# In each second product, the first pair's second turn, convolution products and masks move one half product later

## The chip, the cores and the metric

One core of a Trainium2 chip runs the whole program. The metric is the device time of one execution in microseconds (us). Before the change the median of three executions is 2022.82 us (2015.66 to 2027.95). The profiled execution, from which every row below comes, took 2020.65 us, and its span (first to last instruction) is 2018.8 us.

## The reference

The input x has 64 batches of 64 channels of length 1024. What is computed, cut to what matters:

```
u      = x masked by each batch's length
y      = causal convolution of u with one long kernel per channel, plus D * u, masked again
logits = y @ gate_w ;  r = sum of the two largest logits of each token
h      = relu(y @ up_w) ** 2
shared = h @ down_w
routed = ((y @ fc1_w @ expert_w) * r) @ fc2_w
out    = x + layernorm(shared + routed) * gamma + beta
```

## The kernel before

Two channels of all 64 batches make 128 rows, one *pair* t; there are 32 pairs, and four pairs make a *block* B (eight blocks). Per block there are a first product (y times the up and routed weights, `two_units`, L1503; in block 0 `first_unit`, L1480) and a second product (the squared result times the down weights, `half_product`, L1544). Both work on float16 high and low parts and save multiplications with a seven-product scheme, so additions stand on VectorE before and after. The weights are split and summed once, parked in DRAM, and streamed through a ring of four groups for every block from the SyncE queue (`load_weights`, L942).

A second product is 28 *half products* h = 0 to 27, each 15 matmuls of 128x512 (L1569). While block B's second product runs, TensorE also prepares block B + 1's four pairs, m = 0 to 3, six half products apiece. For pair t of the next block TensorE does, each step behind a half product (main loop, L1599 to L1609):

- `turn(t, 0)` and `turn(t, 1)` (L1412): eight transposes each, of x's high and low part, into the one bank `turn_bank`. Both use the same bank, so the second waits until ScalarE has copied the first out (`u_copy(t, 0)`, L1110, instruction L1116).
- `convolve(t, 0)` and `convolve(t, 1)` (L1428): 24 matmuls each against the pair's Toeplitz slab, both into `wide_bank`; the second waits for VectorE's masked copy of the first (`mask_hid(t, 0)`, L1632, instruction L1641). The slab comes by `next_slab` (L1134), issued from ScalarE's queue.
- `energy(t)` (L1445): eight matmuls over ScalarE's squares (`square(t)`, L1118, instruction L1125), which need `mask_hid(t, 1)`.

The other engines run lists of their own in the same count h, `down_phase` for ScalarE (L1291) and VectorE (L1876), and they wait only on semaphores; an engine's list is strictly in order. What stands in them around a pair:

- ScalarE: `hop_high(B, 4, 1)` (L1253, instructions L1270; the last conversion of the second product's operands, which waits for VectorE's sums `hop_sums`, L1776) stands ahead of `u_copy(t, 0)` of the first pair. Then `down_copy` (L1281), `u_copy(t, 1)`, `x_high(t + 1)` (L1101, L1107), `square(t)`, `next_slab(t + 1)`, `load_x(t + 2)` (L1127, DMAs at L114), and after the energy `op_high(t)` (L1140).
- VectorE: `scale_x(t + 1)` (L1619; its first instruction L1622 waits until GpSimd has masked that pair's x), `x_low(t + 1)` (L1626, L1628), the two `mask_hid`, then `down_take` (L1861) and `norm_hid(t)` (L1644). `x_low` stands ahead of `mask_hid(t, 0)`.
- GpSimd: for each pair `mask_x(t + 1)` (L1046, L1049), which waits for the load, then `op_low_pair(t)` (L1057, L1054).

Of the kernel before, what the change touches and what calls it, by code (L numbers as in the profile page):

```python
# [716 lines left out]
def main(nc, arena, k_dram, wst, x, up_w, down_w, fc2_w, ln_gamma, ln_beta, out,  # L717
         x_mask, mask, id16, ones16, ones32, gate, pair_scale, scales, rho, tau, amax, slab_in):
    s_up, s_w1, s_gate, s_down, s_fc2, s_q, s_aux, s_c, s_route, s_theta = (scales[:, k:k + 1] for k in range(10))
    with ExitStack() as ctx:  # L720
# [165 lines left out]
        def late_unit(h):  # L886

            return EARLY + (h - 6) // 5 if h >= 6 and (h - 6) % 5 == 0 and h <= 26 else None


        LATE_LOADS = {17: 5, 20: 6, 22: 7, 24: 8, 27: 9}

        @block.sync
        def _(sp):
            def store_split(u):
# [201 lines left out]
        def _(act):  # L1097
# [3 lines left out]
            def x_high(t):  # L1101
                buf = x_buf(t)[0]
                act.wait_ge(tau_ready, t)
                act.wait_ge(x_turned, 2 * t)
                if t >= 4 and t % 4 == 0:
                    act.wait_ge(r_mul, 3 * (t // 4))
                act.activation(backwards(arena, 0), buf.rearrange("p (k m) -> p k m", k=KT), ACT.Copy,  # L1107
                               scale=tau[:, t % 2:t % 2 + 1]).then_inc(x_hi, 1)

            def u_copy(t, k):  # L1110
                act.wait_ge(x_turned, 2 * t + k + 1)
                if k == 0:
                    act.wait_ge(convolved, 2 * t)
                    if t == 4:
                        act.wait_ge(four_lo, UNITS)
                act.activation(uT[:, k, :, :], turned(t, k), ACT.Copy).then_inc(u_ready, 1)  # L1116

            def square(t):  # L1118
                act.wait_ge(masked, 2 * t + 2)
                if t % 4 >= 2:  # L1120
                    if t < 4:
                        act.wait_ge(summed, t - 1)
                    else:
                        act.wait_ge(op_loS, t // 2 * 2 - 4)
                act.activation(squares[t % 2], q_half(t), ACT.Square).then_inc(squared, 1)  # L1125

            def load_x(t):  # L1127
                if t >= 4:
                    act.wait_ge(x_lo, t - 1)
                elif t == 3:  # L1130
                    act.wait_ge(x_lo, 1)
                load_x_pair(act, x, x_buf(t)[0], t, x_buf(t)[1])

            def next_slab(t):  # L1134
                act.wait_ge(convolved, 2 * t)
                if t == 4:
                    act.wait_ge(four_lo, UNITS)
                load_slab(act, k_dram, slab, t, slab_in)

            def op_high(t):  # L1140
                B, g = t // 4, t // 2 % 2
                cols = slice(g * P, g * P + P)
                act.wait_ge(normed, t + 1)
                if t % 4 == 0 and B:
                    if B == 1:
                        act.wait_ge(u0_prod, 2 * UNITS)
                    else:
                        act.wait_ge(u_prod, 70 * (B - 1))
                    act.wait_ge(gate_done, B)
                if t % 2 == 0:  # L1150
                    act.activation(ops[:, 1:3, 0, :, cols], Q[:, 2:4, :, :], ACT.Copy).then_inc(op_hiX, 1)  # L1151
                elif t < 4:
                    act.activation(ops[:, 3, 0, :, cols], Q[:, 0, :, :], ACT.Copy)
                    act.activation(ops[:, 0, 0, :, cols], Q[:, 1, :, :], ACT.Copy).then_inc(op_hiY, 1)
                else:
                    act.activation(ops[:, 0, 0, :, cols], Q[:, 1, :, :], ACT.Copy).then_inc(op_hiY, 1)
                    for k in range(2):
                        act.wait_ge(op_sums, t // 2 * 2 - 4 + k + 1)
                        act.activation(ops[:, 3 + 2 * k:5 + 2 * k, 0, :, cols], Q[:, 4 + 2 * k:6 + 2 * k, :, :],
                                       ACT.Copy).then_inc(op_hiS, 1)  # L1160
# [120 lines left out]
            def down_copy(B, g, i):  # L1281
                act.wait_ge(d_half, 28 * B + 4 * i + 2 * g + 2)
                dst = rows[:, g, 1, 0:512] if i == 0 else rows[:, g, 0, 0:512]
                if B:
                    act.wait_ge(out_stored[2 * g + (1 if i == 0 else 0)], 32 * B)
                else:
                    for k in range(2):
                        act.wait_ge(three_stored[k], 32 * 5)
                act.activation(dst, bank[g], ACT.Copy).then_inc(d_act, 1)

            def down_phase(B):  # L1291
                for h in range(GROUPS + 1):
                    if h in (2, 4):
                        down_copy(B, h // 2 - 1, 0)
                    if h in (14, 16):
                        down_copy(B, h // 2 - 7, 3)
                    if B + 1 < BLOCKS:
                        m, r = divmod(h, 6)
                        t = 4 * B + 4 + m
                        if m < 4:  # L1300
                            if r == 1:
                                u_copy(t, 0)
                            if r == 2:
                                u_copy(t, 1)
                                if m < 3:
                                    x_high(t + 1)
                            if r == 4:
                                square(t)
                                if m < 3:
                                    next_slab(t + 1)  # L1310
                                if m < 2:
                                    load_x(t + 2)
                        if r == 0 and m:
                            op_high(t - 1)
                    if B == 0 and late_unit(h - 1) is not None:
                        sum_high(late_unit(h - 1))
# [94 lines left out]
        def _(pe):  # L1411
# [174 lines left out]
            for B in range(BLOCKS):  # L1586
                if B == 0:
                    for u in range(UNITS):
                        first_unit(u)
                        if u == 0:  # L1590
                            gate_logits(0)
                        if u == 1:
                            route_rows(0)
                else:
                    for p in range(UNITS // 2):
                        two_units(B, p)
                        if p == 0:
                            gate_logits(B)
                for h in range(GROUPS):  # L1599
                    half_product(B, h)  # L1600
                    if B + 1 < BLOCKS and h < 24:
                        m, r = divmod(h, 6)
                        t = 4 * B + 4 + m
                        if r < 2:
                            turn(t, r)
                        elif r < 4:
                            convolve(t, r - 2)
                        elif r == 5:
                            energy(t)  # L1609

        @block.vector
        def _(dve):
# [263 lines left out]
            def down_phase(B):  # L1876
                for h in range(GROUPS + 1):
                    for g in range(2):
                        for k, done in enumerate((6, 10, 18, 22, 26)):
                            if h == done + 2 * g:  # L1880
                                down_take(B, g, k)
                    if B + 1 < BLOCKS:
                        m, r = divmod(h, 6)
                        t = 4 * B + 4 + m
                        if m < 4:
                            if r == 1 and m < 3:
                                scale_x(t + 1)
                            if r == 3:
                                if m < 3:
                                    x_low(t + 1)  # L1890
                                mask_hid(t, 0)
                            if r == 4:
                                mask_hid(t, 1)
                        if r == 0 and m:
                            norm_hid(t - 1)
                            if m % 2 == 0:
                                op_sum(t - 1)
                            norm_eps(t - 1)
                            if m % 2 == 0:
                                op_low(t - 1)  # L1900
                    if B == 0 and late_unit(h - 1) is not None:
                        sum_low(late_unit(h - 1))
                    if B == 0 and late_unit(h) is not None:
                        sum_diffs(late_unit(h))
# [130 lines left out]
```

## Time and profile before

| | us |
|---|---|
| median of three executions | 2022.82 |
| profiled execution | 2020.65 |
| its span | 2018.8 |
| TensorE matmuls busy | 1821.4 (90% of the span) |
| VectorE busy | 1223.4 (61%) |
| ScalarE busy | 693.4 (34%) |
| GpSimd busy | 275.9 (14%) |

Busy time of TensorE counts a matmul until its modelled end; matmuls overlap, so a group of 15 that starts every 3.24 us is shown with 3.40 us, and a gap that the profile gives behind a group is 0.16 us shorter than the step in the starts. The time from the start of one group to the start of the next is what counts. In the timelines a row's brackets hold the engine's idle time before it and what ended it.

### The profile page before, as it was taken

How to read it: one execution, taken by the hardware profiler on the slowest of the kernel's cores; microseconds unless marked ns; L12 is line 12 of the kernel's file. 1: busy time of each engine (PE TensorE's matmuls, PEld its weight loads, DVE VectorE, ACT ScalarE, POOL GpSimd, SP SyncE). 2: the span in 40 equal slices, each digit the busy share in tenths (PEclk: the TensorE clock that was granted, in tenths of full speed). 3: DMA queues.
4: the chain of work that ended last, by engine and by line, in shares of the span. 5: the costliest groups of instructions: out<-in, count | busy, mean ns of one | idle time of the engine just before them, and what ended most of it. 6: DMA issues, size and time to landing. Idle time of an engine off the chain costs nothing. (4 is left out here: it accounts for less than half of the span.)

```text
span 2018.8 us, 31726 instructions
## 1 busy us (share of the span) xinstructions
PE 1821.4 (90%) x13418; PEld 1232.1 (61%) x13418; DVE 1223.4 (61%) x2015; ACT 693.4 (34%) x822; POOL 275.9 (14%) x218
## 2 busy tenths in 40 slices
PE   7558867899999998999999999999999999999991
PEld 3436853448855785558755785568655885578640
DVE  7697977656843585437833695448843684358404
ACT  4453654223522244213522243214421253224301
POOL 0021000100311121110211121110211031111101
PEclk9778988999999999999999999999999999999996
DMA  9646679777766566656765677557664676646642
GB/s 285 213 163 218 220 233 304 242 263 285 236 210 203 204 237 226 200 176 235 230 200 183 231 243 236 177 191 244 227 196 174 227 239 214 208 183 226 249 157 73
DMA packets 121054, 437.13 MB, mean 217 GB/s; under 512 B 13776, under 2 KB 40464, under 8 KB 94032
## 3 DMA queue, kind: packets, MB, share of 16 engines
q1 hardware_dynamic: 95840, 385.45, 55.2%
q10 hardware_dynamic: 24944, 49.52, 10.0%
q8 instruction: 106, 1.74, 0.4%
q14 instruction: 36, 0.29, 0.0%
q0 software_dynamic: 128, 0.13, 0.0%
HBM read 381.29 MB, written 53.77 MB: 216 GB/s over the span
## 5 line engine op out<-in xcount | busy, mean ns | idle before, releaser
L1569 PE MATMUL banks<-arena 128*128 128x512 f16 x3360 | 757.7, 382 | 28.0 <-DMA arena<-weight_stream 28.0
L1537 PE MATMUL banks<-arena 128*128 128x256 f16 x5880 | 651.0, 273 | 22.7 <-DVE arena L1758 20.0
L1537 PEld LDWEIGHTS banks<-arena 128*128 128x128 f16 x5880 | 573.5, 98 | 97.7 <-DVE arena L1758 16.8
L1569 PEld LDWEIGHTS banks<-arena 128*128 128x128 f16 x3360 | 323.3, 98 | 396.5 <-DMA arena<-weight_stream 28.6
L1075 POOL TENSOR_TENSOR arena<-arena 128x256 f32<-128x256 f32 x128 | 137.7, 1106 | 677.8 <-DMA arena<-in_x 655.2
L1871 DVE TENSOR_TENSOR arena<-banks,arena 128x512 f32<-128x512 f32 x80 | 55.2, 690 | 285.3 <-PE banks L1569 285.3
L1802 DVE TENSOR_TENSOR arena<-arena 128x768 f16<-128x768 f32 (+1 forms) x160 | 194.0, 1253 | 15.3 <-ACT arena L1270 8.3
L1758 DVE TENSOR_TENSOR arena<-banks,arena 128x512 f32<-128x512 f32 x175 | 120.7, 690 | 97.9 <-PE banks L1537 92.5
L1440 PE MATMUL wide_bank<-arena 128*128 128x512 f16 (+7 forms) x1344 | 173.8, 286 | 2.3 <-ACT arena L1116 2.1
L1440 PEld LDWEIGHTS wide_bank<-arena 128*128 128x128 f16 x1344 | 117.8, 98 | 70.3 <-ACT arena L1116 2.6
L1054 POOL TENSOR_TENSOR arena<-arena 128x512 f16<-128x512 f32 (+1 forms) x34 | 57.3, 1688 | 683.1 <-ACT arena L1151 337.9
L1641 DVE SCALAR_TENSOR_TENSOR arena<-wide_bank,mask 128x512 f32<-128x512 f32 x56 | 38.7, 690 | 157.9 <-PE wide_bank L1440 157.9
L1498 PE MATMUL banks<-arena 128*128 128x256 f16 x960 | 111.4, 281 | 12.5 <-DVE arena L1691 9.3
L1049 POOL TENSOR_TENSOR arena<-arena,x_mask 128x1024 f32<-128x1024 f32 x31 | 73.3, 2367 | 306.3 <-DMA arena<-in_x 306.3
L1498 PEld LDWEIGHTS banks<-arena 128*128 128x128 f16 x960 | 96.4, 101 | 27.0 <-DVE arena L1691 9.6
L1617 DVE TENSOR_TENSOR arena<-arena 128x512 f32<-128x512 f32 x114 | 86.0, 754 | 37.0 <-ACT arena L1251 34.5
L1274 ACT ACTIVATE ln<-ln 128x1 f32<-128x1 f32 x32 | 6.5, 203 | 272.4 <-DVE ln L1840 272.4
L1125 ACT ACTIVATE arena<-arena 128x1024 bf16<-128x1024 f32 x32 | 33.8, 1055 | 191.4 <-DVE arena L1641 191.4
L1270 ACT ACTIVATE arena<-arena 128x1024 f16<-128x1024 f32 x80 | 79.8, 1047 | 26.6 <-DVE arena L1793 26.6
L1695 DVE SCALAR_TENSOR_TENSOR arena<-arena,scales 128x2048 f16<-128x2048 f32 (+2 forms) x40 | 67.9, 1726 | 34.0 <-ACT arena L1188 24.6
L1116 ACT ACTIVATE arena<-turn_bank 128x1024 f16<-128x1024 f16 x56 | 57.1, 1019 | 39.9 <-PE turn_bank L1425 37.2
L1266 ACT ACTIVATE arena<-arena 128x768 f16<-128x768 f32 x80 | 62.7, 831 | 19.8 <-DVE arena L1770 9.0
(228 smaller groups left out, 1503.4 us busy)
## 6 DMA issues: line engine op xcount, KB each, us to landing
arena<-weight_stream SPq DMA_DIRECT2D x210, 1280.0 KB, 6.1
arena<-k_padded ACTq DMA_DIRECT2D x64, 512.0 KB, 6.1
arena<-in_x SPq DMA_DIRECT2D x68, 256.0 KB, 5.1
arena<-in_L_ffn_down_w SPq DMA_DIRECT2D x16, 1024.0 KB, 6.8
out<-arena SPq DMA_DIRECT2D x64, 256.0 KB, 3.5
arena<-in_x ACTq DMA_DIRECT2D x60, 256.0 KB, 7.1
weight_stream<-arena SPq DMA_DIRECT2D x30, 512.0 KB, 3.6
arena<-in_L_ffn_up_w SPq DMA_DIRECT2D x26, 512.0 KB, 7.4
```

Source lines behind the costliest of these rows:

```text
L1049: pool.tensor_tensor(buf, buf, x_mask[:, :], ALU.mult).then_inc(x_masked, 1)
L1075: pool.tensor_tensor(xr[:, cols], xr[:, cols], beta[:, cols], ALU.add).then_inc(xb_done, 1)
L1266: act.activation(hops[:, u + s, 0:3, 0, :], Hq[:, s, 1:4, :], ACT.Copy).then_inc(hop_hi, 1)
L1270: act.activation(hops[:, u + s, 3:7, 0, :], Hq[:, s, 4:8, :], ACT.Copy).then_inc(hop_hi, 1)
L1440: ins = pe.matmul(o[:, d:KT, :], slab[:, j, ks, d * P:d * P + P], uT[:, ku, 0:KT - d, j * B_:j * B_ + B_], start=(d == ks == ku == 0), sto ...
L1498: ins = pe.matmul(acc, wt[:, 2 * n + q, a, k, :], ops[:, o, m, k, :], start=(q == k == j == 0), stop=(q == 1 and k == 3 and j == 2), skip_ ...
L1537: ins = pe.matmul(o, wt[:, a, k, :], ops[:, A_OP[i], m, k, :], start=(i < 3 and k == j == 0), stop=(k == 3 and j == 2), skip_group_check=True)
L1569: ins = pe.matmul(o, hops[:, u, A_OP[i], a, g * P:g * P + P], wt[:, m, :], start=(i < 3 and u == n == 0), stop=(u == UNITS - 1 and n == 2) ...
L1617: link(dve.tensor_tensor(o, a, b, op))
L1695: return dve.scalar_tensor_tensor(out=stage[:, :, 1, :], in0=raw, scalar=scale, in1=stage[:, :, 0, :], op0=ALU.mult, op1=ALU.subtract)
L1758: dve.tensor_tensor(Hq[:, :, dst, :], two_banks(b), Hq[:, :, src, :], ALU.add).then_inc(u_ev, 1)
L1802: ins = dve.tensor_tensor(hops[:, u + s, lo:hi, 1, :], Hq[:, s, lo + 1:hi + 1, :], hops[:, u + s, lo:hi, 0, :], ALU.subtract)
```

## The change

The step index r that places a pair's work behind the half products h = 6m + r is no longer h mod 6 for the first pair (m = 0): behind h = 1 nothing is done, and steps 1 to 4 (second turn, first convolution product, second convolution product, and the copies, masks, square and loads that go with them) stand at h = 2 to 5. Steps that are bound to h mod 6 stay: the first turn, the first copy, `scale_x`, the energy at h = 5, and what follows at h = 6. The other three pairs keep their places.

```diff
+        def conv_step(h):
+            m, r = divmod(h, 6)
+            return m, ((0, None, 1, 2, 3, 4)[r] if m == 0 else r)
...
 ScalarE, down_phase
-                        m, r = divmod(h, 6)
+                        m, r = conv_step(h)
-                            if r == 1:
+                            if h % 6 == 1:
                                 u_copy(t, 0)
                             if r == 2:
                                 u_copy(t, 1)
                                 ...
-                        if r == 0 and m:
+                        if h % 6 == 0 and m:
                             op_high(t - 1)
...
 TensorE
-                        m, r = divmod(h, 6)
+                        m, r = conv_step(h)
-                        if r < 2:
+                        if r in (0, 1):
                             turn(t, r)
-                        elif r < 4:
+                        elif r in (2, 3):
                             convolve(t, r - 2)
-                        elif r == 5:
+                        if h % 6 == 5:
                             energy(t)
...
 VectorE, down_phase
-                        m, r = divmod(h, 6)
+                        m, r = conv_step(h)
-                            if r == 1 and m < 3:
+                            if h % 6 == 1 and m < 3:
                                 scale_x(t + 1)
                             if r == 3:
                                 ...
-                        if r == 0 and m:
+                        if h % 6 == 0 and m:
                             norm_hid(t - 1)
```

## Rows read from the trace of the kernel before

**Rows 1.** The page, first part: busy time, share of the span and instructions of each engine.

```profile
PE 1821.4 (90%) x13418; PEld 1232.1 (61%) x13418; DVE 1223.4 (61%) x2015; ACT 693.4 (34%) x822; POOL 275.9 (14%) x218
```

**Rows 2.** Waits, whole span: who waited for whom, total us, times, longest us.

```profile
PE turn_bank L1425 <- ACT arena L1116: 28.4, 13, 4.6
```

**Rows 3.** Chain that ended last, block 5's second product: start us, us, what.

```profile
1449.70 0.60 DVE arena L1791
...
1451.90 1.04 ACT arena L1270
1452.94 0.92 ACT arena L1116
```

**Rows 4.** Timeline of PE, block 1's second product: start, us, instructions, idle before.

```profile
553.03 3.40 PE L1569 MATMUL banks<-arena 128*128 128x512 f16 x15
556.27 0.61 PE L1425 MATMUL turn_bank<-id,arena 128*128 128x128 f16 x8
556.72 3.40 PE L1569 MATMUL banks<-arena 128*128 128x512 f16 x15
562.61 0.62 PE L1425 MATMUL turn_bank<-id,arena 128*128 128x128 f16 x8 [2.49 <-ACT arena L1116]
...
572.48 3.10 PE L1440 MATMUL wide_bank<-arena 128*128 128x512 f16 x24
575.42 6.64 PE L1569 MATMUL banks<-arena 128*128 128x512 f16 x30
...
582.34 3.40 PE L1569 MATMUL banks<-arena 128*128 128x512 f16 x15
...
617.38 0.62 PE L1425 MATMUL turn_bank<-id,arena 128*128 128x128 f16 x8 [1.31 <-ACT arena L1116]
```

**Rows 5.** Timeline of PE, the same turn in blocks 0, 2 and 3.

```profile
326.29 1.03 PE L1425 MATMUL turn_bank<-id,arena 128*128 128x128 f16 x8 [3.09 <-ACT arena L1116]
...
786.39 1.04 PE L1425 MATMUL turn_bank<-id,arena 128*128 128x128 f16 x8 [4.61 <-ACT arena L1116]
787.22 4.65 PE L1569 MATMUL banks<-arena 128*128 128x512 f16 x15
...
1009.76 0.62 PE L1425 MATMUL turn_bank<-id,arena 128*128 128x128 f16 x8 [2.77 <-ACT arena L1116]
```

**Rows 6.** Stretch of block 2 by windows: busy of each engine, PEclk, DMA, GB/s.

```profile
786.00:792.00 6.00, 5.61 (x25) 2.81 (x26) 4.14 (x8) 2.99 (x4) 0.00 (x0) 0.72 0.15 61
```

**Rows 7.** Timeline of ACT and its DMA queue, block 1's second product.

```profile
561.55 1.00 ACT L1116 ACTIVATE arena<-turn_bank 128x1024 f16<-128x1024 f16 x1
...
576.35 1.06 ACT L1125 ACTIVATE arena<-arena 128x1024 bf16<-128x1024 f32 x1 [3.07 <-DVE arena L1641]
...
577.86 1.54 ACTq L114 DMA_DIRECT2D arena<-in_x  x2
...
603.92 1.98 ACTq L114 DMA_DIRECT2D arena<-in_x  x2
```

**Rows 8.** Timeline of DVE, blocks 1 and 2.

```profile
575.62 0.69 DVE L1641 SCALAR_TENSOR_TENSOR arena<-wide_bank,mask 128x512 f32<-128x512 f32 x1 [5.34 <-PE wide_bank L1440]
...
590.51 1.22 DVE L1622 TENSOR_REDUCE amax<-arena 128x1 f32<-128x1024 f32 x1 [4.96 <-POOL arena L1049]
...
593.90 1.28 DVE L1628 SCALAR_TENSOR_TENSOR arena<-arena,tau 128x1024 f16<-128x1024 f32 x1 [0.58 <-ACT arena L1107]
...
780.17 2.61 DVE L1791 TENSOR_TENSOR arena<-arena 128x512 f32<-128x512 f32 x1
```

**Rows 9.** Timeline of POOL, blocks 1 and 2.

```profile
588.28 2.13 POOL L1049 TENSOR_TENSOR arena<-arena,x_mask 128x1024 f32<-128x1024 f32 x1
...
617.74 2.49 POOL L1049 TENSOR_TENSOR arena<-arena,x_mask 128x1024 f32<-128x1024 f32 x1 [4.17 <-DMA arena<-in_x]
...
779.71 2.52 POOL L1049 TENSOR_TENSOR arena<-arena,x_mask 128x1024 f32<-128x1024 f32 x1 [13.14 <-DMA arena<-in_x]
```

**Rows 10.** DMA issues, 577 to 579.5 us: KB each, median us from issue to landing.

```profile
arena<-in_x ACTq DMA_DIRECT2D x2, 256.0 KB, 6.9
```

## The prediction

> **What bounds the kernel now.** I read the page's busy shares first: TensorE's matmuls fill 90% of the span, no other engine more than 61% [rows 1]. So the question is where TensorE waits, and the list of waits answers it. Inside the second products one name stands far ahead: the turn (L1425) waiting for ScalarE's copy (L1116), 28.4 us in 13 waits [rows 2]. The timeline of TensorE splits these. In block 1 the first pair's second turn comes 2.49 us late and the third pair's 1.31 us late [rows 4]. The first-pair wait is there in all seven second products that prepare a next block: 3.09, 4.61 and 2.77 us in blocks 0, 2 and 3 [rows 5], and in blocks 4, 5 and 6 the row of block 1 repeats with 2.49, 2.56 and 2.49. These seven make 20.5 us; six third-pair waits of 1.31 make the other 7.9.
>
> The chain of waits says why the first pair is late: VectorE's sums for the last operands, ScalarE's conversion of them (1.04), and then the copy out of the turn's bank (0.92), which stands behind that conversion in ScalarE's list [rows 3]. In block 1 the copy runs from 561.55 and ends at 562.55 [rows 7], and the second turn starts at 562.61 [rows 4]. TensorE is late for work that another engine cannot bring sooner.
>
> **The change, part by part.** First, the lists. On ScalarE, VectorE, GpSimd and SyncE, put h = 0 to 6 of the first pair side by side before and after: nothing that moves from h = 1 to 4 passes anything else, because `down_copy` at h = 2 and 4 keeps its side, `scale_x` stays at h = 1, and the first `down_take`, the norm and block 0's late sums come at h = 6. The instructions stand in the same order; no queue of those four is reordered, and no DMA passes another on its queue. Only TensorE's order changes. With H for a half product, T, C and E for turn, convolution and energy:
>
> before: H0 T0 H1 T1 H2 C0 H3 C1 H4 H5 E H6
> after: H0 T0 H1 H2 T1 H3 C0 H4 C1 H5 E H6
>
> Nothing is added or removed; each of T1, C0, C1 steps behind one half product, and H2 comes in front of T1. So the price is only a matter of waits. The starts of block 1 give the steps [rows 4]: a half product 3.24 (553.03 to 556.27), a turn 0.45 (556.27 to 556.72), a convolution 2.94 (572.48 to 575.42).
>
> *T1.* H1 starts at 556.72, H2 at 559.96, and T1 could start at 563.20. The copy allows 562.61. The wait is gone, with 0.59 to spare. Without a wait T1 would have started at 559.96 before, so 2.65 us are saved: the gap of 2.49 and the 0.16 by which the modelled end of a half product overlaps what follows.
>
> *C0.* It needs the second copy, about 1.0 after T1; H3 (3.24) covers it.
>
> *C1.* It needs the masked copy of C0's result, 0.69 [rows 8]; H4 (3.24) covers it, as H3 did.
>
> *E.* Here one half product of cover goes, from two to one. C1 ends at 575.42 [rows 4], the mask runs at 575.62 for 0.69 [rows 8], the square at 576.35 for 1.06 [rows 7]: 1.99 after C1. H5 covers 3.24, so 1.2 us are left. If that cover were gone too, the cost would be 2.0 per block.
>
> *H6.* After the change, H3 starts at 563.65, C0 at 566.89, H4 at 569.83, C1 at 573.07, H5 at 576.01, E at 579.25, H6 at 579.70. Before, H6 started at 582.34 [rows 4]: 2.64 earlier, the whole wait. Later pairs keep their spacing to E, and the third-pair wait of 1.31 stays, since its chain begins at TensorE's own E of the second pair.
>
> *The loads.* One thing is tied to C1 and is late relative to TensorE: the square, the slab load and the load of the third pair's x. That x load was issued at 577.86, 2.44 after C1's end [rows 7]. Now C1 ends at 576.01 and the load goes out at 578.45: 0.6 later on the clock, while its user comes 2.64 earlier. What is late next would be this chain: landing, GpSimd's mask, `scale_x`, ScalarE's high part, `x_low`, and behind `x_low` in VectorE's list the second pair's `mask_hid`, for which that pair's second convolution waits. Counting back: that convolution was due 16.8 after H6's start, at 599.1 (four half products, two turns, a convolution: 4 x 3.24 + 2 x 0.45 + 2.94), now at 596.5. Mask 0.69 and `x_low` 1.28 come before it, so `x_low` may start at 594.4; from `scale_x` to `x_low` it took 3.39 (590.51 to 593.90) [rows 8], from GpSimd's mask to `scale_x` 2.23 (588.28 to 590.51) [rows 8, 9]. The x has to have landed by about 588.8, 10.3 us after its first issue. Its median from issue to landing was 6.9 [rows 10], and GpSimd found it landed: its row at 588.28 has no wait for a DMA [rows 9]. That is the low end, a cost of nothing. The high end is the same load one pair later: issued at 603.92 [rows 7], masked as it landed at 617.74 [rows 9], 13.8 us. The difference is what runs beside it. A ring load is released there by H10, which ends 1.4 us after the x load's issue (599.1 + 2.94 + 3.24 = 605.3 against 603.92); for our load the ring load released by H6 came 7.7 us after it, and will come 4.5 us after it (585.58 against 577.86, then 582.94 against 578.45). By then most of slab and x have moved, so I take a landing about 8.5 us after issue, near the low row, and a cost of nothing; ends 0 and 3.5 us per block, and nothing below, since TensorE waits for this load nowhere now.
>
> Here a rule speaks against the change. The Trainium skill, "DMA: Bandwidth & Descriptors", section "Issuing engines are not separate DMA queues", says that transfers started by different engines end up on the same 16 DMA engines and interleave. The 6.9 beside a late ring load and the 13.8 beside an early one agree with it; taken to the full it makes the first rival.
>
> **The sum.** Blocks 1, 4 and 6: 2.65 each, 7.95. Block 5: 2.72. Block 3: 2.77 + 0.16 = 2.93. Block 2: there VectorE's L1791 took 2.61 instead of 0.60 [rows 3, 8] beside GpSimd's mask at 779.71 [rows 9], so the copy came later and the wait was 4.77; H2 covers 3.24 of it and 1.5 stays. After that long wait the granted clock was 0.72 of full over 786 to 792 [rows 6]; the turn took 1.04 instead of 0.62 and the half product 4.65 instead of 3.40 [rows 4, 5], some 1.6 us, which a wait of 1.5 should not bring (the waits of 2.5 did not). Together 4.84. Block 0: at most 3.25; its clock is low anyway and its own weight loads wait later, so I take 2.8, with ends 0 and 3.25. Sum: 21.2 us. Against the profiled execution's 2020.65 that gives 1999.4. The median is 2.2 above that execution; carried over it would be 2001.6. I say 2000.5.
>
> **The rivals.**
>
> 1. *The third pair's x comes late.* If it lands as the load one pair later does, 13.8 us after issue, it is 3.5 past its limit, and the second pair's second convolution waits 3.5 in each of seven blocks: 24.5 against 21.2, or 2024. For it: the shared engines, and the ring load 3.2 us nearer. Against: the ring load still comes 4.5 us after the issue, not 1.4, and the ring loads that before ran into the slab's start now go out earlier, behind H2 and H3. Half of it would be 2012.
>
> 2. *Slower: the same wait, and the clock falls behind it.* Place: second pair's second convolution. In block 2 a wait of 4.6 us was followed by a stretch at 0.72 that cost 1.6 [rows 5, 6]. If a late x makes a wait long enough for that in every block, the price is 3.5 + 1.6 = 5.1 per block, 35.7 in all, less 21.2: 2035. It decides from a landing 10.3 us after issue, and is slower than before from 2.65 + 0.4 us past that. Against: waits of 2.5 and 2.8 us in five blocks left the turn at 0.62 [rows 4, 5].
>
> 3. *The change does not do what it says.* The margin at T1 is 0.59 us. If ScalarE's list were late by as much as in block 2 everywhere, 1.5 would stay in every block, but each block would still give 3.24; so this costs time only against an undisturbed execution: 1.5 in six more blocks, 2009.5.
>
> **How the numbers follow.** Forecast 0.70; rival 1 whole or in part 0.15; rival 2 0.07; rival 3 0.08. The three executions of before span 6 us to either side, and about 0.5% (10 us) is what a measurement of this kernel can tell from no change. The forecast's own range is 1993 to 2008. The range that should hold 8 in 10 goes down to 1993 and up to 2018, into the partial cases of rivals 1 and 3. Faster by over 0.5%: 0.70, half of rival 3 and a third of rival 1, together 0.79. Slower: 0.07 and a little of rival 1, 0.08. The rest, 0.13, is within 0.5%.
>
> **What would show it.** In the changed kernel's timeline of TensorE, in each of seven blocks, two half products stand before the first pair's second turn, and that turn has no wait on L1116 (block 2's kind aside). Waits of L1425 on L1116 fall from 13 to about 6, 28.4 us to about 8. From H0 to H6 a block takes 26.7 instead of 29.3. No wait stands before L1452 or before the second pair's second convolution on L1641. GpSimd's mask of the third pair's x starts without a long wait for in_x. The prediction is wrong if that mask waits and L1440 waits behind it, or if the wait returns before the energy.

## The result and the profile after

The changed kernel takes 1996.62 us (median of six executions, 1993.91 to 1998.66); the kernel before, in the same comparison, 2025.11 (2015.66 to 2029.30). The ratio is 0.9868, 95% interval 0.9848 to 0.9887: 26.7 us less, between 23 and 31. The forecast was 2000.5 and faster; the direction and the mechanism hold, and the saving came out some 5 us larger than the 21.2 of the sum. The profiled execution of the changed kernel spans 1995.3 us, 23.5 less than the one of before.

The page's busy shares of the changed kernel, to be read against [rows 1]; TensorE's work is the same 13418 matmuls:

```profile
PE 1816.0 (91%) x13418; PEld 1230.5 (62%) x13418; DVE 1215.3 (61%) x2015; ACT 692.3 (35%) x822; POOL 275.9 (14%) x218
```

The waits of the changed kernel (lines moved by seven: the turn is L1432, the copy L1123, the convolution L1447, the masked copy L1648). [rows 2] had 28.4 us in 13 waits of the turn:

```profile
DVE amax L1629 <- POOL arena L1056: 68.5, 17, 9.0
...
PE turn_bank L1432 <- ACT arena L1123: 7.9, 6, 1.3
...
PE wide_bank L1447 <- DVE arena L1648: 0.7, 1, 0.7
```

Six waits of 1.3 are left, the third pair's. The last row is new, a single wait of the convolution for a masked copy. The first row says where it comes from, and block 4 below shows it; before, that row was

```profile
DVE amax L1622 <- POOL arena L1049: 44.1, 13, 5.0
```

TensorE in block 1, against [rows 4]:

```profile
548.10 3.40 PE L1576 MATMUL banks<-arena 128*128 128x512 f16 x15
551.34 0.61 PE L1432 MATMUL turn_bank<-id,arena 128*128 128x128 f16 x8
551.78 6.64 PE L1576 MATMUL banks<-arena 128*128 128x512 f16 x30
558.26 0.61 PE L1432 MATMUL turn_bank<-id,arena 128*128 128x128 f16 x8
...
571.06 3.40 PE L1576 MATMUL banks<-arena 128*128 128x512 f16 x15
574.30 0.61 PE L1459 MATMUL turn_bank<-arena,ones 128*128 128x128 bf16 x8
574.75 3.40 PE L1576 MATMUL banks<-arena 128*128 128x512 f16 x15
```

Two half products stand ahead of the second turn, no bracket behind it, none at the energy (L1459). From H0 (548.10) to H6 (574.75) are 26.65 us; before they were 29.31 (553.03 to 582.34).

The same two steps for all blocks, from the starts of the half products in each trace (us; "before" three times, the second and third from executions told of below):

```
H0 to H6 in block        0      1      2      3      4      5      6
before                 38.27  29.31  33.05  29.59  29.31  29.38  29.30
before, second         38.16  29.31  29.37  31.14  31.08  31.05  29.31
before, third          40.79  30.99  29.71  31.01  29.31  30.96  29.39
changed                34.96  26.64  26.64  26.64  26.65  26.64  26.65
changed, second        35.84  26.64  26.68  26.64  26.64  26.64  26.64
H6 to H12
before                 28.90  26.64  26.64  26.64  26.64  26.64  26.64
changed                27.09  26.68  26.64  26.64  27.51  26.64  26.64
```

Of the 23.5 us, blocks 1 to 6 give 20.1 from H0 to H6 (6 x 26.64 against 179.94); block 4 gives 0.9 back from H6 to H12; block 0 gives 4.0 over its whole second product (H0 to H24 124.9 instead of 129.0); the rest is 0.3 from the start-up and the first products, which vary by a us or two between any two executions.

Block 4 of the changed kernel, ScalarE's queue, GpSimd, VectorE, TensorE: the only new wait in blocks 1 to 6:

```profile
1230.30 1.60 ACTq L114 DMA_DIRECT2D arena<-in_x  x2
```

```profile
1242.12 2.13 POOL L1056 TENSOR_TENSOR arena<-arena,x_mask 128x1024 f32<-128x1024 f32 x1 [4.02 <-DMA arena<-in_x]
```

```profile
1244.36 1.22 DVE L1629 TENSOR_REDUCE amax<-arena 128x1 f32<-128x1024 f32 x1 [9.02 <-POOL arena L1056]
```

```profile
1249.78 3.10 PE L1447 MATMUL wide_bank<-arena 128*128 128x512 f16 x24 [0.71 <-DVE arena L1648]
```

This is the first rival's chain, link by link: the third pair's x lands 11.8 us after its issue, GpSimd has waited 4.0 for it, VectorE 9.0 for GpSimd, and the second pair's second convolution starts 0.71 late.

### The profile page after: what moved, and what is told of

The parts are those of the page before. It is cut to its first block and busy times, and to the rows that moved or that the text cites. A ratio compares the mean times of both kernels' runs of the same rounds, so it can differ in the third digit from the quotient of the medians.

```text
span 1995.3 us, 31726 instructions
## 1 busy us (share of the span) xinstructions
PE 1816.0 (91%) x13418; PEld 1230.5 (62%) x13418; DVE 1215.3 (61%) x2015; ACT 692.3 (35%) x822; POOL 275.9 (14%) x218
## 5 line engine op out<-in xcount | busy, mean ns | idle before, releaser
L1576 PE MATMUL banks<-arena 128*128 128x512 f16 x3360 | 754.9, 381 | 29.8 <-DMA arena<-weight_stream 29.8
L1809 DVE TENSOR_TENSOR arena<-arena 128x768 f16<-128x768 f32 (+1 forms) x160 | 188.9, 1222 | 15.3 <-ACT arena L1277 8.3
L1447 PE MATMUL wide_bank<-arena 128*128 128x512 f16 (+7 forms) x1344 | 173.8, 286 | 2.3 <-issue 1.3
L1447 PEld LDWEIGHTS wide_bank<-arena 128*128 128x128 f16 x1344 | 117.7, 98 | 70.7 <-issue 3.3
L1648 DVE SCALAR_TENSOR_TENSOR arena<-wide_bank,mask 128x512 f32<-128x512 f32 x56 | 38.6, 690 | 152.3 <-PE wide_bank L1447 152.3
L1629 DVE TENSOR_REDUCE amax<-arena 128x1 f32<-128x1024 f32 x31 | 37.7, 1215 | 68.5 <-POOL arena L1056 68.5
L1123 ACT ACTIVATE arena<-turn_bank 128x1024 f16<-128x1024 f16 x56 | 57.0, 1018 | 42.0 <-PE turn_bank L1432 39.2
```

What stands on the lines that cost most here:

```text
L1447: ins = pe.matmul(o[:, d:KT, :], slab[:, j, ks, d * P:d * P + P], uT[:, ku, 0:KT - d, j * B_:j * B_ + B_], start=(d == ks == ku == 0), sto ...
L1576: ins = pe.matmul(o, hops[:, u, A_OP[i], a, g * P:g * P + P], wt[:, m, :], start=(i < 3 and u == n == 0), stop=(u == UNITS - 1 and n == 2) ...
L1809: ins = dve.tensor_tensor(hops[:, u + s, lo:hi, 1, :], Hq[:, s, lo + 1:hi + 1, :], hops[:, u + s, lo:hi, 0, :], ALU.subtract)
```

## The experiments

**The changed kernel again, and before again.** No edit.

> The changed kernel once more, on the chip of the next three. Theory: the wait of the first pair's second turn is gone in every execution; 1993 to 1999 us, no wait of the turn on the copy in the first pair of any block, 1.31 us in the third pair of six blocks. Rival (part of the gain was chance in the profiled execution): waits of 1 us and more before the second pair's second convolution in several blocks, and over 2000 us.

1995.99 us, ratio 0.9871 (0.9857 to 0.9885). The table's fifth row: no wait in the first pair; the second pair's second convolution is late by at most 0.2 (H6 to H12: 26.81 in block 1, 26.84 in block 5, 26.64 or 26.65 in the others). So block 4's 0.9 is not that block's: it is what is left when x lands late, here or there.

> The kernel before once more, for the spread of its executions. Theory: the wait of the first pair's second turn is 2.5 to 2.6 us in most blocks and over 4 us in those blocks where GpSimd's mask of the second pair's x falls on VectorE's sums for the last operands; how many such blocks there are differs between executions and makes their spread: here 0 to 3 of them. Rival: the waits are the same in every execution, and the spread comes from the start-up or the first products.

2024.27 us. The waits were 2.49 to 2.86 in blocks 1 to 6, none over 4; the theory of this run was wrong. Yet blocks 3, 4 and 5 took 31.1 from H0 to H6 and the others 29.3. Block 3 in this execution:

```profile
1008.93 1.03 PE L1425 MATMUL turn_bank<-id,arena 128*128 128x128 f16 x8 [2.86 <-ACT arena L1116]
1009.76 4.50 PE L1569 MATMUL banks<-arena 128*128 128x512 f16 x15
```

and the granted clock over the second turn and what follows, block 1 and block 3 (PEclk is the third figure from the end):

```profile
560.00:572.00 12.00, 9.51 (x58) 4.83 (x57) 7.51 (x13) 5.96 (x8) 2.85 (x1) 1.00 0.87 280
...
1003.00:1015.00 12.00, 9.14 (x43) 4.25 (x41) 9.20 (x14) 5.84 (x7) 2.21 (x1) 0.86 0.74 255
```

Behind the wait the turn took 1.03 instead of 0.62 and the half product 4.50 instead of 3.40, as in block 2 of the first trace [rows 5, 6]: for a few us the clock is at the lower of its two levels (1.2 instead of 2.4 GHz). A wait of 2.5 to 2.9 us, like those that left the clock alone, can bring that. Less the wait itself, the stretch from H0 to H6 is 1.5 to 1.7 longer in these three blocks.

> The kernel before a third time, for the clock behind the waits. Theory: of the six waits of 2.5 us and more in blocks 1 to 6 some, 1 to 4, have a granted clock below 1 behind them, and each of these blocks takes 1.7 to 1.8 us longer from H0 to H6 than the 29.3 of the others. Rival: all six take 29.3 to 29.6.

2025.19 us. Three of the six blocks (1, 3 and 5: 31.0) against 29.3 to 29.7. Over the three executions of before, 7 of 18 such waits had the fall behind them, one of them the 4.6 us wait; it cost 1.4 to 1.7 each time.

**Fill the wait with work nobody reads.** In the kernel before:

```diff
                     half_product(B, h)
                     if B + 1 < BLOCKS and h < 24:
                         ...
+                        if h == 1:
+                            pe.wait_ge(route_read, t // 4)
+                            for n in range(12):
+                                pe.matmul(wide_bank[:, :], hops[:, 0, A_OP[0], 0, 0:P],
+                                          ring[:, group_slot(GROUPS * B + 14), 0:512], start=True, stop=True,
+                                          skip_group_check=True)
                         if r < 2:
                             turn(t, r)
```

> The kernel before with 12 more matmuls of 128x512 behind the second half product, ahead of the first pair's second turn, whose results nothing reads: TensorE works through the 2.6 us that it waited, and the turn comes when it came. Theory (part of what the wait cost is the clock: behind some of these waits, blocks 3 to 5 of the second execution of before, the granted clock fell and the stretch from H0 to H6 took 31.1 instead of 29.3): no block takes more than 29.4 from H0 to H6 unless the sums came late, and the time falls by 2 to 6 us though the work grows: 2016 to 2021 us, with a smaller spread than before's. Rival (only the waiting itself costs): no change or slower by some us, 2022 to 2028.

2017.30 us against 2022.31, ratio 0.9971 (0.9960 to 0.9983): 84 matmuls more, and faster by some 5 us. The spread, which was to shrink, is nearly the same (8.5 us against 9.9). Block 3, where the filler (L1607) takes the place of the wait:

```profile
1004.64 2.75 PE L1607 MATMUL wide_bank<-arena 128*128 128x512 f16 x12
1007.71 0.62 PE L1425 MATMUL turn_bank<-id,arena 128*128 128x128 f16 x8 [0.31 <-ACT arena L1116]
1008.17 3.40 PE L1569 MATMUL banks<-arena 128*128 128x512 f16 x15
```

```profile
1003.00:1015.00 12.00, 11.69 (x72) 5.96 (x71) 8.38 (x13) 5.57 (x6) 2.13 (x1) 1.00 0.80 284
```

The turn comes as late as before, the clock stays, and H0 to H6 takes 29.31 to 29.72 in all six blocks. So the wait cost its length and, in about two blocks of an execution, 1.4 to 1.7 of clock behind it.

**Only ScalarE's copy earlier.** In the kernel before, TensorE untouched, blocks 1 to 6:

```diff
                 one_quarter(B, 4, 0, 5)
+                if B + 1 < BLOCKS:
+                    u_copy(4 * B + 4, 0)
                 hop_high(B, 4, 1)
                 down_phase(B)
...
-                            if r == 1:
+                            if r == 1 and (m or B == 0):
                                 u_copy(t, 0)
```

> The kernel before, TensorE's order as it was; only in blocks 1 to 6 ScalarE copies the first pair's first turn out ahead of the last conversion of the operands instead of behind it. Theory (the wait was the copy's place behind that conversion, which itself waits for VectorE's sums): the waits of the first pair go in these six blocks, 2.65 to 2.93 us each, 16 us, and 2 to 5 more from blocks where the sums came late; the third pair keeps 1.31; block 0 keeps its 3: 2000 to 2006 us. Rival (half a product of cover is needed whatever ScalarE does): the waits stay, 2015 to 2028 us.

2008.31 us, ratio 0.9918 (0.9893 to 0.9943), slower than the expected 2000 to 2006. The wait at the turn is gone in all six blocks without any step of TensorE moving: its cause was the copy's place behind the conversion. But the convolution now waits. Block 1, TensorE and VectorE:

```profile
562.95 0.61 PE L1427 MATMUL turn_bank<-id,arena 128*128 128x128 f16 x8
...
573.60 1.70 PE L1442 MATMUL wide_bank<-arena 128*128 128x512 f16 x8 [0.62 <-DVE arena L1643]
```

```profile
571.56 1.28 DVE L1630 SCALAR_TENSOR_TENSOR arena<-arena,tau 128x1024 f16<-128x1024 f32 x1 [1.22 <-ACT arena L1107]
572.77 0.68 DVE L1643 SCALAR_TENSOR_TENSOR arena<-wide_bank,mask 128x512 f32<-128x512 f32 x1
```

In five blocks the second convolution waits 0.62 to 0.99 for the first's masked copy, which stands in VectorE's list directly behind `scale_x` and `x_low` (L1630), and these come only after VectorE's last work on the operands (in block 2 the first convolution waits 1.33 for the second copy). H0 to H6 is 27.4 to 28.2 here, 26.64 in the changed kernel: a second limit lay 2 us behind the first, and the half product of delay covers both. Block 0, which this version leaves as it was, took 40.64 in this execution.

**The copies first, for both late pairs.** As above, and for the third pair `u_copy` ahead of the last two conversions of `op_high` (`early` is that pair, and its copy is left out at its old place):

```diff
...
                     act.activation(ops[:, 0, 0, :, cols], Q[:, 1, :, :], ACT.Copy).then_inc(op_hiY, 1)
+                    if early is not None:
+                        u_copy(early, 0)
                     for k in range(2):
                         act.wait_ge(op_sums, t // 2 * 2 - 4 + k + 1)
...
```

> The kernel before, with TensorE's order as it was; in blocks 1 to 6 ScalarE copies the first turn's bank ahead of the conversion that it stood behind, for the first pair ahead of the last conversion of the operands, for the third ahead of the last two conversions of op_high. Theory (the wait was the copy's place in ScalarE's list): both waits go without any step of TensorE moving: 2.65 and 1.47 us in six blocks, 24.7 us, plus some 3 us of block 2's kind, and block 0 keeps its wait: 1992 to 1997 us on an execution of 2020.65, and no wait of GpSimd for the third pair's x. Rival (the gain of the change came from TensorE's new order itself, or the conversion behind the copy then makes the second product wait): waits before H4 or H5, and over 2010 us.

1997.57 us, ratio 0.9875 (0.9859 to 0.9891), half a us above the expected range. H12 to H18 falls from 28.12 to 26.64 in all six blocks; H0 to H6 keeps the second limit (27.4 to 27.6, block 2 26.64). It equals the changed kernel: what it gains at the third pair it loses at the second limit and in block 0, whose wait it keeps.

**Only the turn moved.** In the changed kernel, TensorE's part:

```diff
                         if r in (0, 1):
                             turn(t, r)
-                        elif r in (2, 3):
+                        if m == 0 and h in (2, 3):
+                            convolve(t, h - 2)
+                        elif m and r in (2, 3):
                             convolve(t, r - 2)
```

> The changed kernel, but only the second turn is moved; both convolution products of the first pair stand where they stood, the first directly behind the second turn. Theory (each moved step needs its own half product of cover): the first convolution waits for the second copy, 1.02 us and the signals around it, some 1.3 us in each of seven blocks, 9 us; 2004 to 2008 us. The x load of the third pair goes out 2 us earlier, so no wait before the second pair's second convolution. Rival (the second turn alone carries the gain): 1994 to 1999 us.

2010.66 us, ratio 0.9933 (0.9909 to 0.9957), slower than the changed kernel by 14.7 in the medians and 12.5 in the ratios, more than the 9 expected. Block 1, then block 0:

```profile
568.08 0.61 PE L1432 MATMUL turn_bank<-id,arena 128*128 128x128 f16 x8
569.81 3.11 PE L1447 MATMUL wide_bank<-arena 128*128 128x512 f16 x24 [1.12 <-ACT arena L1123]
```

```profile
332.50 5.54 PE L1447 MATMUL wide_bank<-arena 128*128 128x512 f16 x24 [4.19 <-issue]
```

The convolution waits 1.12 for the second copy in each of blocks 1 to 6 (H0 to H6 27.93, 1.29 more than the changed kernel, as expected). The rest is block 0: there the convolution now comes 4.19 too early, the bracket names no releaser, and the first half of the slab was asked for at 325.6 and landed at 332.4. The convolution itself then took 5.54 instead of 3.10, at a granted clock of 0.55 (332.5 to 338); H0 to H6 is 40.4 instead of 35 to 36. So the first convolution needed a half product of its own. The second convolution's was not taken away by itself here: what it covers is seen in the kernel with only the copy earlier.

**One step too far.** In the changed kernel the second convolution goes behind H5, directly ahead of the energy:

```diff
-                        elif r in (2, 3):
+                        elif m and r in (2, 3) or h == 3:
                             convolve(t, r - 2)
+                        elif h == 5:
+                            convolve(t, 1)
```

> The changed kernel with the first pair's second convolution one half product later still, behind H5 and directly ahead of the energy. Theory: with its cover gone the energy waits for mask and square, 2.0 us in seven blocks; and the third pair's x, asked for 3.24 us nearer to its use where only 0 to 1 us were left, makes the second pair's second convolution wait 2 to 4 us. Together 4 to 6 us a block, 28 to 42 in all: 2024 to 2038 us. Rival (x is not the limit): only the energy's 14 us, 2010 us.

2020.52 us, ratio 0.9985 (0.9965 to 1.0004): just under the expected 2024 to 2038, and all of the gain lost. Block 4:

```profile
1246.76 0.62 PE L1459 MATMUL turn_bank<-arena,ones 128*128 128x128 bf16 x8 [1.88 <-ACT arena L1132]
...
1265.72 3.10 PE L1447 MATMUL wide_bank<-arena 128*128 128x512 f16 x24 [1.56 <-DVE arena L1650]
```

The energy waits 1.88 in every block (H0 to H6 28.69, 2.05 more than the changed kernel; 2.0 was the term). The second pair's second convolution waits in five of six blocks, 0.2 to 1.6, not 2 to 4: the energy's own wait moves the user of x back by 2.0, so x is only 1.2 nearer. That was overlooked in the expectation.

**The x load ahead of the slab.** In the changed kernel, first pair:

```diff
+                                if m == 0:
+                                    load_x(t + 2)
                                 if m < 3:
                                     next_slab(t + 1)
-                                if m < 2:
+                                if m == 1:
                                     load_x(t + 2)
```

> The changed kernel with the first pair's load of x issued ahead of the slab load instead of behind it. Theory (the x load's landing has become the next limit, and block 4's 0.71 us wait before the second pair's second convolution is its excess): x lands some 2 us earlier, GpSimd's mask of the third pair's x no longer waits for it, the wait in block 4 does not occur, and the time falls by 0 to 2 us against the changed kernel. Rival (the x load does not matter, block 4's wait has another cause): such a wait stays. Second rival: the slab now lands late, waits before the second pair's first convolution, slower by several us.

1996.86 us, ratio 0.9872 (0.9859 to 0.9886), the changed kernel's time. From issue to landing in block 4, first the changed kernel, then this one (the row gives the median of the load's two halves; from the first issue to the last landing it is 11.8 and 4.7):

```profile
arena<-in_x ACTq DMA_DIRECT2D x2, 256.0 KB, 9.3
```

```profile
arena<-in_x ACTq DMA_DIRECT2D x2, 256.0 KB, 3.8
```

```profile
1240.88 2.13 POOL L1056 TENSOR_TENSOR arena<-arena,x_mask 128x1024 f32<-128x1024 f32 x1
```

As in this row of block 4, GpSimd no longer waits for the third pair's x in any block, and H6 to H12 is 26.64 in all of blocks 1 to 6. The 0.9 that it takes away is as much as block 0 may lose (H6 to H12 30.6 there, 27.1 and 28.2 in the two executions of the changed kernel); whether that is the slab coming later was not tried.

**The third pair too.** In the changed kernel, one line:

```diff
-            return m, ((0, None, 1, 2, 3, 4)[r] if m == 0 else r)
+            return m, ((0, None, 1, 2, 3, 4)[r] if m in (0, 2) else r)
```

> The changed kernel with the same later steps for the third pair too. Theory (half a product of cover takes the place of the wait, whatever pair it is): the 1.31 waits of blocks 1 to 6 go, 1.31 + 0.16 each, 8.8 us in six blocks, nothing else comes, since the third pair issues no load of x: 1987 to 1989 us. Rival (the time comes back at the energy or at the fourth pair's slab, which is then asked for 3.24 us nearer to its use): waits before the energy or the fourth pair's first convolution, 1996 us or more.

1991.51 us, ratio 0.9839 (0.9826 to 0.9853), slower than the expected 1987 to 1989. H12 to H18 falls from 28.12 to 26.64 in all six blocks, 8.9 us, and no wait comes in its place there; the medians differ by 4.5, the ratios by 6.5. Part of the difference stands in block 2 of the profiled execution: TensorE, VectorE, GpSimd:

```profile
782.94 0.62 PE L1432 MATMUL turn_bank<-id,arena 128*128 128x128 f16 x8 [1.30 <-ACT arena L1123]
```

```profile
776.72 2.61 DVE L1798 TENSOR_TENSOR arena<-arena 128x512 f32<-128x512 f32 x1
```

```profile
776.54 2.24 POOL L1056 TENSOR_TENSOR arena<-arena,x_mask 128x1024 f32<-128x1024 f32 x1 [13.35 <-DMA arena<-in_x]
```

This is block 2's kind [rows 8, 9]: GpSimd's mask runs from 776.54, VectorE's sum takes 2.61, and 1.5 us of the wait stay behind the half product, as the prediction had it, without a fall of the clock. A late x costs 0.9 in block 4 (H6 to H12 27.57), and block 0 takes 27.45 from H18 to H24 instead of 26.64, a cost that was not followed up.

**Both.** The third pair later too, and the x load first in blocks 1 to 6 (block 0 as in the changed kernel):

```diff
-            return m, ((0, None, 1, 2, 3, 4)[r] if m == 0 else r)
+            return m, ((0, None, 1, 2, 3, 4)[r] if m in (0, 2) else r)
...
+                                if m == 0 and B:
+                                    load_x(t + 2)
                                 if m < 3:
                                     next_slab(t + 1)
-                                if m < 2:
+                                if m == 1 or m == 0 and B == 0:
                                     load_x(t + 2)
```

> The changed kernel with the later steps for the third pair too, and in blocks 1 to 6 the first pair's load of x ahead of the slab load. Theory (the third pair's wait is worth 1.48 in six blocks, and the early x takes away the wait of block 4, 0.9): 8.9 + 0.9 less than the changed kernel's 1996, 1986 to 1991 us, and no TensorE wait over 0.2 us in blocks 1 to 6 of the second products, unless the sums came late. Rival (part of it comes back, as the changed kernel with the third pair alone gained 4.5 of 8.9 by the medians): 1991 to 1994.

1987.90 us, ratio 0.9827 (0.9807 to 0.9846), the fastest version here. All of H0 to H6, H6 to H12 and H12 to H18 take 26.64 in blocks 1 to 6, which is what the half products, turns, convolutions and energy add up to: in these stretches no wait of TensorE is left.

## Why the prediction was right, and where its sizes were off

*What bounds.* One name does not stand far ahead inside the second products, as the prediction read it. The list of waits before also has

```profile
PE banks L1569 <- DMA arena<-weight_stream: 28.0, 3, 19.2
```

three waits for weights in block 0's second product, as long in sum as the 28.4 of the turn. The change leaves them (29.8 after), so the reading cost the forecast nothing. Nor was TensorE late for work that another engine could not bring sooner: moving ScalarE's copy alone took the wait away.

*The lists.* Only TensorE's order was to change. The instruction lists bear that out: ScalarE's, VectorE's, GpSimd's and SyncE's are the same, line for line; TensorE's differs in the seven second products alone.

*T1, C0, C1, E.* The times came out as worked out: H6 was to come 26.7 after H0; it comes 26.64. The covers of C0 and E are shown by taking them away: 1.29 a block for C0, 2.05 for E. One cover was not seen: C1's half product also covers VectorE's chain from the last sums through `x_low`. The prediction took C1's only need as 0.69 of mask; with the turn on time and no delay, C1 waits up to 1.0.

*The loads.* The place was right and the landing mis-sized. The prediction put it about 8.5 us after issue, with 10.3 as the limit. From the first issue to the last landing the profiled changed kernel has 8.2 to 11.8 in blocks 1 to 6, 10.3 in the mean; before it was 7.1 to 9.1 by the same reading (7.7 in block 1, where the 6.9 of the prediction is the median of the load's two halves). The limit was nearer to 11, since the load goes out 24.8 after H0 and not 25.4 as worked out; in the two executions H6 to H12 grows by 0.2 at landings of 11.1 and by 0.9 at 11.8. GpSimd's mask, which was to start without a long wait, waits 1.3 to 4.0. Of the first rival's 3.5 per block, TensorE saw 0 to 0.9. By the prediction's own sign of being wrong, that mask waiting and the convolution behind it, it failed in block 4 of the first trace.

What made the landing late is not the nearer ring load, as far as the traces go. The Trainium skill, "DMA: Bandwidth & Descriptors", section "Issuing engines are not separate DMA queues", which the prediction weighed for this, says that transfers started by different engines run on the same 16 DMA engines and interleave. The loads one pair later agree with it: they took 11.7 to 14.8 with a ring load issued at most 1.6 behind them (blocks 1 to 6 of all thirteen traces). But the third pair's x landed soonest where the ring load was nearest among the changed kernel's blocks: in block 3, 8.2 and 8.0 in its two executions, with the ring load 4.4 and 4.6 behind. What goes with the landing is the step between the issues of the slab's second half and of x. In the eleven traces with the slab first, blocks 1 to 6, the 27 loads issued 0.5 behind the slab took 9.2 to 11.8, six of them with the ring load as far off as 8.5; the 39 issued 1.0 or more behind it took 7.1 to 9.1. The change moved most blocks from the second kind to the first. Whether the step is the cause, and what sets it, was not tried.

*The sum.* The forecast's 21.2 is below the interval of what was measured (23 to 31). Two terms were too small. One is the clock. The prediction counted 1.6 for block 2 alone and said that waits of 2.5 do not bring the fall. In the first trace they did not; in two more executions of before they did so in six blocks of twelve, at 1.4 to 1.7 each: 3.8 an execution in the mean of the three, 2.2 more than was counted. With the wait filled by work the time fell by about 5 us. So the first trace, one with few such falls, made the wait look cheaper than it is over many executions. The changed kernel has none in blocks 1 to 6 in either trace. The other is block 0, taken at 2.8 and held to give at most 3.25. From H0 to H24 it took 129.0, 128.8 and 134.5 in the three executions of before, 124.9 and 127.0 in the two of the changed kernel: 4.8 less in the mean, with more spread than the other blocks, and not taken apart further. In the mean of these five traces blocks 1 to 6 give 21.0 from H0 to H6 (18.4 was predicted), block 0 gives 4.8, and the late x takes 0.6: 25.2, which lies inside the interval.

*Block 2.* Its wait was to keep 1.5; in the changed kernel's traces the mask began later, the sums were not slowed, and none was left. That is luck: in two of the three executions of before the mask did not slow them either. Where it did, in the version with the third pair, 1.46 stayed.

*The rivals.* The first is real and small; the second did not occur, for the wait never reached the length; the third shows in one block, of the version with the third pair.

## What to carry to other kernels

When an engine waits for a short step of another, read what stands ahead of that step in the other's list: here either the waiting work could go later behind ready work, or the copy could go earlier, and the first was worth more, by 12 us: 6 because it covered a second limit behind the first, the rest in block 0, which the earlier copy left as it was. For each moved step count the time from its end to every later user, DMA issues included, and take the landing from a stretch with the same neighbours. On TensorE a wait of a few microseconds costs its length and, now and then, a stretch at the lower clock; several traces are needed to see how often.

## What the runs showed of the hardware

TensorE's clock can fall behind waits of about 2.5 us in an otherwise busy stretch: it did behind 7 of the 18 first-pair waits of 2.48 to 4.61 us in blocks 1 to 6 of three traces. The half product behind each of the seven took 4.45 to 5.09 instead of 3.40, the turn ahead of it 0.62 to 1.04 instead of 0.62. Behind none of the waits of 1.3 (third pair) and 1.9 (energy) did the block take longer than the wait. What separates the seven from the other eleven, whose lengths overlap theirs, stays open. And useless matmuls in place of such a wait made the program faster by 0.3% (0.2 to 0.4).

A load of x of two times 256 KB took 4.4 to 6.3 us ahead of the slab load on its queue and 7.1 to 11.8 behind it (blocks 1 to 6 of two and of eleven traces).
